# First-stage products on parts of the array, reordered last turns, and an end in halves, in a four-stage fp32 kernel

## The edit

The `w_c` and `gate` products are made in halves of 64 weight columns. c2q (attention weights times q) and q2c (batch weights times c) go from 128x128 products with block-diagonal operands to 64x64 ones on quarters of the array, each batch of a tile into its own PSUM bank; q2c's operand is then one column, copied at once. ScalarE loads its activation tables at set places. The three turns without an attention group get an order of their own. In `phase_c` the value projections of the last group move from the group before into its own slots, and the feed-forward part of the last group is made in two halves of two tiles, the first before the last tile's attention is done. The diff, cut:

```diff
@@ -195,33 +195,43 @@
                     yield from (("ct", a), ("qt", a))
                 if c is not None:
                     yield ("gate", c)
+                if a is None:
+                    yield from filled_last(b, c, d)
+                    continue
                 if d is not None:
                     yield ("down", d, 0)
-                if a is not None:
-                    yield ("s", a)
+                yield ("s", a)
                 if t == 0:
                     yield ("wl", 0)
                 if d is not None:
                     yield ("down", d, 1)
                 if c is not None:
                     yield ("sums", c)
-                if c == G - 1:
-                    yield ("totals", 0)
-                if a is not None:
-                    yield ("mrow", a)
+                yield ("mrow", a)
                 if b is not None:
                     yield ("z", b)
-                if a is not None:
-                    yield from (("at", a), ("bcol", a))
+                yield from (("at", a), ("bcol", a))
                 if c is not None:
                     yield from (("up", c, j) for j in range(SC // 2))
-                if a is not None:
-                    yield from (("c2q", a), ("q2c", a))
+                yield from (("c2q", a, 0), ("c2q", a, 1))
                 if c is not None:
                     yield from (("up", c, j) for j in range(SC // 2, SC))
                 if b is not None:
                     yield ("xt", b)
 
+
+        def filled_last(b, c, d):
+            if b is not None:
+                yield from (("z", b), ("sums", c), ("down", d, 0), ("down", d, 1))
+            elif c is not None:
+                yield from (("down", d, 0), ("sums", c), ("totals", 0), ("down", d, 1))
+            else:
+                yield from (("down", d, 0), ("down", d, 1))
+            if c is not None:
+                yield from (("up", c, j) for j in range(SC))
+            if b is not None:
+                yield ("xt", b)
+
         USES = list(filled())
...
@@ -429,15 +438,17 @@
 
             def take_a(g):
                 if g >= 1:
-                    act.wait_ge(full, full_at("c2q", g - 1))
+                    act.wait_ge(full, full_at("c2q", g - 1, 1))
                 act.wait_ge(full, full_at("at", g))
                 act.copy(a_t[:], bank("at", g)[:]).then_inc(at_ready, 1)
 
             def take_c2q(g):
                 if g >= 1:
                     act.wait_ge(full, full_at("z", g - 1))
-                act.wait_ge(full, full_at("c2q", g))
-                act.copy(c2q_t[:], bank("c2q", g)[:]).then_inc(c2q_ready, 1)
+                for b in range(NB):
+                    act.wait_ge(full, full_at("c2q", g, b))
+                    act.copy(c2q_t[:].rearrange("p (k b c) -> p k b c", b=NB, c=S)[:, :, b, :],
+                             bank("c2q", g, b)[:, 0:GT * S].rearrange("p (k c) -> p k c", c=S)).then_inc(c2q_ready, 1)
 
             def take_hidden(g, js):
...
             act.wait_ge(zeros_set, 1)
-            act.activation(warm[:], minus_half[:, 0:1], ACT.Exp)
+            load_table(ACT.Exp)
             normalise1(0)
             act.wait_ge(w_loaded, 48)
             for t in range(TURNS):
                 a, b, c, d = groups_of(t)
                 if a is not None:
                     take_c_and_q(a)
+                    load_table(ACT.Exp)
                 if t == 0:
                     act.wait_ge(full, full_at("wl", 0))
                     act.copy(wl_t[:].rearrange("p a b -> p (a b)"), bank("wl", 0)[:]).then_inc(wl_copied, 1)
@@ -472,16 +487,20 @@
                     if a + 1 < G:
                         normalise1(a + 1)
                     take_a(a)
+                    if c is not None:
+                        load_table(ACT.Gelu)
                 if c is not None:
                     take_hidden(c, range(SC // 2))
                 if a is not None:
                     take_c2q(a)
+                if a is None and b is not None:
+                    take_xn(b)
                 if c is not None:
                     take_hidden(c, range(SC // 2, SC))
                 if t == 0:
                     act.wait_ge(shared_loaded, 64)
                     act.copy(ws1_s.high[:], ws1[:]).then_inc(ws1_high, 1)
-                if b is not None:
+                if a is not None and b is not None:
                     take_xn(b)
             act.wait_ge(diff_ready, 1)
             act.activation(ratio[:], diff[:], ACT.Exp).then_inc(ratio_ready, 1)
...
@@ -656,11 +675,9 @@
 
             def spread_batches(g):
                 if g >= 1:
-                    dve.wait_ge(full, full_at("q2c", g - 1))
+                    dve.wait_ge(full, full_at("c2q", g - 1, 1))
                 dve.wait_ge(full, full_at("bcol", g))
-                for b in range(NB):
-                    h = slice(b * S, b * S + S)
-                    dve.tensor_copy(b_diag[h, :, b], bank("bcol", g)[h, 0:GT]).then_inc(bdiag_ready, 1)
+                dve.tensor_copy(b_col[:], bank("bcol", g)[:, 0:GT]).then_inc(bcol_ready, 1)
 
             def add_z(g):
                 dve.wait_ge(x_offset, g + 1)
@@ -682,11 +699,13 @@
             def weighted(g):
                 if g >= 1:
                     dve.wait_ge(full, full_at("z", g - 1))
-                dve.wait_ge(full, full_at("q2c", g))
-                dve.tensor_tensor(cq_t[:].rearrange("p (n c) -> p n c", c=S), c_t[g % 2][:].rearrange("p (n c) -> p n c", c=S),
-                                  bank("q2c", g)[:, 0:GT * NB].unsqueeze(2).to_broadcast([P, GT * NB, S]),
-                                  ALU.mult).then_inc(cq_ready, 1)
-                dve.wait_ge(c2q_ready, g + 1)
+
+                dve.wait_ge(c2q_ready, NB * (g + 1))
+                for b in range(NB):
+                    dve.tensor_tensor(cq_t[:].rearrange("p (k b c) -> p k b c", b=NB, c=S)[:, :, b, :],
+                                      c_t[g % 2][:].rearrange("p (k b c) -> p k b c", b=NB, c=S)[:, :, b, :],
+                                      bank("c2q", g, b)[:, GT * S:GT * S + GT].unsqueeze(2).to_broadcast([P, GT, S]),
+                                      ALU.mult).then_inc(cq_ready, 1)
                 dve.tensor_tensor(cc_t[:], c2q_t[:], c_t[g % 2][:], ALU.mult).then_inc(cc_ready, 1)
 
             def add_shared(g, half):
...
@@ -695,22 +714,42 @@
                 dve.tensor_tensor(x_g, x_g, bank("down", g, half)[:, 0:GT // 2 * D].rearrange("p (k d) -> p k d", d=D),
                                   ALU.add).then_inc(x_added, 1)
 
+            def finish_groups(b, c, d):
+
+                if c is not None:
+                    low_xn(c)
+                    slots(c)
+                if b is not None:
+                    add_z(b)
+                    statistics(b, mv2, var2, var2_ready)
+                add_shared(d, 0)
+                if c == G - 1:
+                    place_tiles()
+                if b is not None:
+                    normalise2(b)
+                add_shared(d, 1)
+                if b is not None:
+                    bias_experts()
+                if c == G - 1:
+                    compare_choices()
+                    place_rows()
...
@@ -719,29 +758,21 @@
                     add_shared(d, 0)
                 if c is not None:
                     slots(c)
-                if c == G - 1:
-                    add_shared(d, 1)
-                    place_tiles()
-                    compare_choices()
-                    place_rows()
-                if a is not None:
-                    shift_batches(a)
-                    attention_weights(a)
-                    batch_weights(a)
-                if d is not None and c != G - 1:
+                shift_batches(a)
+                attention_weights(a)
+                batch_weights(a)
+                if d is not None:
                     add_shared(d, 1)
                 if b is not None:
                     add_z(b)
-                if a is not None:
-                    spread_batches(a)
+                spread_batches(a)
                 if b is not None:
                     statistics(b, mv2, var2, var2_ready)
+                if t + 2 < G:
+                    statistics1(t + 2)
                 if b is not None:
                     normalise2(b)
-                if a is not None:
-                    weighted(a)
-                if t + 2 < G:
-                    statistics1(t + 2)
+                weighted(a)
                 if t == 0:
...
@@ -775,7 +806,10 @@
                 w = begin("s", g)
                 pe.wait_ge(ct_ready, 3 * g + 1)
                 for k in range(GT):
-                    pe.matmul(w[:, GT * S + k:GT * S + k + 1], c_t[g % 2][:, k * P:(k + 1) * P], w_c[:, 0:1], start=True, stop=True)
+                    for b in range(NB):
+                        o = k * P + b * S
+                        pe.matmul(w[b * S:b * S + S, GT * S + k:GT * S + k + 1], c_t[g % 2][:, o:o + S], w_c[:, 0:1],
```

(221 more changed lines are left out.)

32 lines of the change are left out of this document (10 added, 22 removed).

## The computation

```python
def _L0_xattn_ref(c, q, ...):            # c = layernorm(x), q = ctx_1024
    s = (c @ w_c + b_c)[:, :, None] + (q @ w_q + b_q)[:, None, :] + einsum('bcd,bqd,d->bcq', c, q, w_cq) + b_cq
    c2q_att = einsum('bcq,bqd->bcd', softmax(s, axis=2), q)
    b_att = softmax(max(s, axis=2), axis=1)
    q2c_att = einsum('bc,bcd->bd', b_att, c)[:, None, :]
    return concatenate([c, c2q_att, c * c2q_att, c * q2c_att], axis=-1) @ W_l.T + b_l
def _L0_ffn_ref(x, ...):                 # 8 experts, top 2, exact gelu, and a shared one
    combine = softmax weights of the top 2 of x @ gate_w + gate_b
    out = sum_e combine[:, e] * (gelu(x @ w1[e] + b1[e]) @ w2[e] + b2[e])
    return out + gelu(x @ ws1 + bs1) @ ws2 + bs2
def _L1_xattn_ref(x, ctx, mask, wq, wk, wv, wo):   # 16 heads of 64
    return softmax(q k^T / 8 + mask) v, then wo
def _L1_ffn_ref(x, w1, b1, w2, b2):
    return relu(x @ w1 + b1) @ w2 + b2             # 128 -> 512 -> 128
x = x + _L0_xattn_ref(_layernorm(x), ctx_1024); x = x + _L0_ffn_ref(_layernorm(x))
x = x + _L1_xattn_ref(_layernorm(x), ctx_1024, mask); x = x + _L1_ffn_ref(_layernorm(x))
```

## Baseline

| | us |
|---|---|
| median of 3 runs | 1360.03 (1357.98 to 1361.28) |
| profiled execution: its time / its span | 1360.98 / 1359.3 |
| busy over the span: PE, DVE, ACT, POOL | 1285.2, 997.3, 788.3, 526.2 |
| 150 to 250 us: PE, DVE, ACT, POOL busy; clock | 96.4, 85.2, 60.7, 63.3; 1.00 |
| 300 to 330 us: PE, DVE busy; clock | 23.4, 20.6; 0.89 |
| 330 to 350 us: PE, DVE busy; clock | 7.1, 9.0; 0.66 |
| 1280 to 1340 us (three stretches of 20): PE, DVE busy; clock | 47.6, 41.7; 1.00, 0.83, 0.97 |
| w_c products to w_c products, two turns running: starts | 263.25, 281.40 |
| one group's 16 score instructions: start, and start of what follows | 264.13, 264.74 |
| a last turn: 32 down instructions, start, duration | 314.39, 5.59 |

### Profiler output for the unedited kernel

The page is one execution under the profiler, slowest core; times in us unless marked ns, Lnnn a source line. Parts: engine busy times, 40 slices in busy tenths (PEclk is TensorE's granted clock), DMA queues, the critical chain, the costliest instruction groups (busy, mean ns, idle before and its releaser), DMA issues.

```text
span 1359.3 us, 41969 instructions
## 1 busy us (share of the span) xinstructions
PE 1285.2 (95%) x16208; PEld 1148.6 (84%) x16209; DVE 997.3 (73%) x2445; ACT 788.3 (58%) x1501; POOL 526.2 (39%) x557
## 2 busy tenths in 40 slices
PE   6999999995999999989999999999999999999976
PEld 5888888884899999977788888888888888888866
DVE  4788888876655555536787888788878887888673
ACT  3466655642655555555666666666667666766632
POOL 2466666655122122246435334533443344332000
PEclk9899999997999999998999999999999999999988
DMA  3124232211422222222101110111011101110000
GB/s 105 59 75 133 76 126 75 78 65 65 140 76 75 77 77 77 69 57 59 29 11 37 29 37 10 37 29 38 12 34 30 37 17 30 29 37 14 10 2 17
DMA packets 86511, 71.07 MB, mean 52 GB/s; under 512 B 25072, under 2 KB 73200, under 8 KB 86352
## 3 DMA queue, kind: packets, MB, share of 16 engines
q1 hardware_dynamic: 74752, 42.71, 10.9%
q0 software_dynamic: 11600, 26.10, 6.3%
HBM read 40.73 MB, written 28.05 MB: 51 GB/s over the span
## 4 chain that ended last, share of the span: by engine, by line
PE 54%; DVE 1%; issue 1%; ACT 1%; POOL 0%; DVEq 0%; ACTq 0%
PE c_ps_w L83 24%; PE c_ps_w L1597 9%; PE c_ps_s L1563 5%; PE c_ps_w L1586 5%; PE c_ps_w L1614 4%; PE c_ps_w L1572 4%; PE c_ps_w L1494 1%; DVE c_shifted L1975 0%; DVE c_shifted L1981 0%; DVE c_r_max L1980 0%; ACT c_o_t L1778 0%; ACT c_h_t L1793 0%; ACT c_q_t L1742 0%; ACT c_p_t L1771 0%; DVE c_xn_t_low L1900 0%
## 5 line engine op out<-in xcount | busy, mean ns | idle before, releaser
L1381 POOL DMA_INDIRECT c_back<-sorted_y,k_y_row_of x112 | 117.0, 1045 | 117.6 <-PE c_ps_w L1586 65.7
L1407 POOL TENSOR_TENSOR c_rstd<-c_var,c_minus_half 128x1 f32<-128x1 f32 x64 | 35.5, 554 | 322.3 <-DVE c_var L1958 322.1
L92 POOL DMA_INDIRECT sorted_x<-a_xn,f_slot_of x128 | 127.0, 992 | 72.3 <-issue 36.2
L1597 PEld LDWEIGHTS c_ps_w<-c_wo,c_o_t 128*128 128x128 f32 x1024 | 126.4, 198 | 20.8 <-ACT c_o_t L1778 9.5
L1597 PE MATMUL c_ps_w<-c_wo,c_o_t 128*128 128x128 f32 x1024 | 131.8, 284 | 8.6 <-ACT c_o_t L1778 8.6
L1139 PE MATMUL d_ps_y<-e_w_all,d_h_t 128*128 x1136 | 138.1, 275 | 0.3 <-ACT d_h_t L1088 0.3
L1139 PEld LDWEIGHTS d_ps_y<-e_w_all,d_h_t 128*128 128x128 f32 x1136 | 132.8, 192 | 0.5 <-issue 0.5
L1010 POOL DMA_DIRECT2D sorted_y<-d_y_rows x71 | 50.8, 716 | 207.3 <-DVE d_y_rows L1041 203.1
L1750 ACT ACTIVATE c_q_t<-c_ps_w 128x512 f32<-128x512 f32 x120 | 70.4, 603 | 83.3 <-PE c_ps_w L83 82.3
L1975 DVE TENSOR_TENSOR c_shifted<-c_ps_s,c_mask 128x1024 f32<-128x1024 f32 x64 | 78.3, 1224 | 54.7 <-PE c_ps_s L1563 54.1
L1088 ACT ACTIVATE d_h_t<-d_ps_h,d_biases 128x256 f32<-128x256 f32 x284 | 111.6, 477 | 2.1 <-PE d_ps_h L83 1.7
(11 more groups left out here) (260 smaller groups left out, 3648.7 us busy)
## 6 DMA issues: line engine op xcount, KB each, us to landing
d_x_rows<-sorted_x SPq DMA_DIRECT2D x71, 128.0 KB, 2.1
sorted_y<-d_y_rows POOLq DMA_DIRECT2D x71, 128.0 KB, 2.2
k_X<-in_x SPq DMA_DIRECT2D x16, 256.0 KB
a_q_rows<-in_ctx SPq DMA_DIRECT2D x16, 256.0 KB
ctx_cols<-a_q_t SPq DMA_DIRECT2D x16, 256.0 KB
k_ctx_raw<-ctx_cols SPq DMA_DIRECT2D x16, 256.0 KB, 3.9
out<-k_X SPq DMA_DIRECT2D x16, 256.0 KB, 3.3
sorted_x<-a_xn,f_slot_of POOLq DMA_INDIRECT x128
```

The lines of the kernel that those rows point to most:

```text
L92: pool.indirect_dma_start(out=sorted_x, out_offset=bass.IndirectOffsetOnAxis(ap=slot_of[:, choice, t:t + 1], axis=0), in_=xn2[:, k, :], in ...
L1381: pool.indirect_dma_start(out=(back_1 if g == 1 else back)[:, choice, k, :], out_offset=None, in_=sorted_y, in_offset=bass.IndirectOffsetO ...
L1597: last = pe.matmul(w[:, 0:D], o_t[:, j, :], wo[:, j, :], start=(j == 0), stop=(j == J - 1))
```

## Forecast, written ahead of the run

TensorE was taken to pace the first stage, busy 96.4 us of 100, VectorE next at 85.2. Gains of 14 + 4 + 7 = 25 us, less 2 for new waits, gave 1337 us, range 1325 to 1348.

## On the chip

New time over old: 0.9805, so faster.

The changed kernel takes 1333.55 us (median of 8 runs, 1331.55 to 1336.14) beside 1359.86 us before on the same chips (8 runs): ratio 0.9805, 95% interval 0.9791 to 0.9819, or 26.3 us less. The profiled execution has a span of 1331.9 us, 27.4 less than before.

A forecast was written before the change was run, and what follows sets the result against it.

The forecast's parts named there:

- 14 us from shorter products: First stage: shorter gate, w_c, c2q and q2c products save 17 us, counted as 14, 0.9 from each of 16 turns.
- 4 from the last turns: Last turns of the first stage: half of 5.6 us of down products before the last sums, and earlier z, give 4 us.
- 7 from the end: End of the kernel: halved up and down, smaller transposes and copies, and moved value products together save 7 us.
- 2 for new waits: Whole kernel: 2 us of the summed 25 us gain are kept back for new waits.
- The reason given for the price: First-stage products streaming one to eight columns cost the load of 128 weight columns; w_c and gate should fall to about 12.3 us.
- The rule on shared rows: c2q and q2c on quarters: every second instruction keeps its rows, so between 18 and 38 ns each, 14 us per group.
- should keep up: First stage: VectorE, busy 85.2 us of 100, loses one small copy, gains one operation and keeps pace with TensorE.
- the filled wait: First stage: VectorE's statistics now fill its wait for the root, helping it keep up; no gain of its own was counted.
- The tables: First stage: activation tables, loaded during waits, leave the path from scores to weights; no size given.
- The moved value products: Last group's values move from a full stage into slots where TensorE is busy 82%, saving 3 us.
- Halving up and down: Behind the last tile: halving saves 4.7 us, smaller transposes and copies 0.8, less 1.5 of first-half work outside waits.
- The slow way: Quarters don't overlap, 48 ns each; VectorE delayed 1 us a turn and end gains lost: about 1366 us.

## Afterwards

### Why the prediction came out right, and what in it was wrong

The forecast was 1337 us, in a range of 1325 to 1348, as a sum of 14 us from shorter products, 4 from the last turns and 7 from the end, less 2 for new waits. Measured: 1333.55 us beside 1359.86. The main cause of the gain is the first stage, whose turns went from 18.14 to 17.10 us. Two things did this. VectorE computes the next group's statistics while it waits for the root that GpSimd takes: with all products wide again, a turn took 17.67 us, so the new order is worth 0.47 us of it. And TensorE's four narrow product groups got 1.13 us a turn shorter, of which the turn kept 0.57. The second needs the first: with the products narrow and VectorE's statistics at their old place, turns took 18.3 or 19.6 us.

The mechanism of the forecast, narrow products on the pacing engine, is thus half of the gain in a turn. That the total came within 4 us is in part luck. The products gave 3.5 us less than forecast and the last turns 2.8 less. VectorE's new order, which had no term, gave 5.8 (with wide products the last c2q starts at 285.8 us, before at 291.5), the end gave 2.7 more than forecast, and the 2 us kept back for new waits weren't needed. These errors nearly cancel.

**The products are worth 10.5 us, not 14.** With all four groups wide again, and all else as changed, the kernel took 1344.1 us and the expert stage began 10.5 us later. The forecast took 14 from 17 us of busy time; the busy time of the four fell by 24.2 us. So the totals were too small a forecast for the busy time and too large a one for the time: with w_c and gate alone wide, a turn paid 0.25 us for 0.70 us of products.

**The reason given for the price was incomplete.** The forecast said that products which stream few columns cost the load of 128 weight columns. What they stream matters little indeed: w_c with one column and c2q with 128 both took 0.88 us for 8 instructions, 110 ns each. But in halves there are twice the instructions with half the columns, so just as many weight columns are loaded, and w_c takes 0.49 us, 31 ns an instruction. The page "TensorE: Matmul & The Clock Gate" of the Trainium skill, under "LDWEIGHTS (loading the stationary operand)", says that a load goes by its columns and that one of 32 rows takes as long as one of 128. By that alone the halves would have gained nothing; no run here varies the rows alone. The instructions on two halves of the array follow each other 31 ns apart and those on four quarters 16, which fits two and four that overlap. The forecast had the right number because it read it from the score products, which already ran on halves (38 ns from start to start).

**The rule on shared rows was wrong.** The forecast put c2q between 18 and 38 ns an instruction, because every second one keeps the rows of the one before. c2q takes 0.51 us for 32, 16 ns, as little as the third stage's value products (1.09 us for 64 from start to start), of which each changes both rows and columns. q2c takes 0.69 to 0.75 us for 32 in most turns, more than c2q, and saved only some 0.06 us a turn. It is not the single column that costs this: in the last turn with an attention group the same 32 instructions take 0.53 us. The page "TensorEngine Tiling (Array Packing)" of the Trainium skill, under "Instruction Overhead", says that one column has the same latency as 60, and the 0.53 us beside c2q's 0.51 agree. Under "Key Properties" it says that a change of tiling mode drains the engine. No run prices that here, and it isn't what makes q2c slow in the other turns, for the same full-size products follow it in the last one. What does is open.

**VectorE "should keep up" was the step that could have failed.** It was read from busy time (85.2 of 100 us) and not from its waits. In a turn of the kernel before, VectorE was busy 15.4 us and waited 1.3 for the root and 0.6 for the scores; the other 0.8 us of the 18.14 are small gaps between its operations. Only the wait for the scores gets shorter when TensorE gets faster, so there was no room for a turn of 17.1. The forecast named the filled wait, but put its worth at nothing. With the statistics alone put back to their old place, and all products narrow, the kernel took 1353.8 us, 20.3 more than the changed one. There VectorE came late to the scores' maxima, the transposition of the maxima waited 1.5 us a turn, and in six turns of ten TensorE's clock then fell to 1.2 GHz for some 3 us. The last c2q started at 296.2 us, 4.7 later than in the kernel before, where this wait was 0.45 us a turn. So the shorter products without the new order made the first stage longer and not shorter (VectorE's weighted operands, two operations that wait for ScalarE's copies, were the changed kernel's too; no run parts them). Why the wait grew from 0.45 to 1.5 us is only in part known: with the statistics back, VectorE also starts on the scores later than its own last operation explains.

**The tables were worth nothing.** The forecast said that the activation tables, loaded during waits, leave the path from scores to weights. They do, but with each table loaded at its first use again the kernel took 1333.2 us. In that kernel a load stands before the exponential of the scores in 13 turns. The path ends at a transposition which stands behind 3.6 us of z products on TensorE, so 1.3 us more on it is hidden. The page "ScalarE: Activation LUTs" of the Trainium skill, under "What ACT_TABLE_LOAD costs", gives 1283 ns for the load and about 2.66 us with the drain. The traces of the two kernels have 28 loads of 1.28 us each in the first stage, and the next operation starts 0.01 us behind one: no drain shows there.

**The last turns gave 1 to 2 us, not 4.** The expert stage came 17.7 us earlier, of which 16.5 were there at the last c2q; the totals of the last group came 18.3 us earlier. So 1.9 us were won up to the totals, and 0.6 of them lost again on the way to the experts. The down products did in part leave the way of the last sums, but the 16 that still stand before them took 3.75 us, where 32 had taken 5.59: 234 ns an instruction at a granted clock of 0.50, where it had been 175 at 0.67. This term of the sum was mis-sized, 4 for 1.2 us.

**The end gave 9.7 us, not 7, and about 3 of them can't be traced to the change.** The moved value products were put at 3 us, and that is what they gave. With them back in the group before, four full slots took 44.6 us in place of 40.5, three of the last slots 30.2 in place of 30.0, and the last one 1.4 us less (18.2 in place of 19.6), which makes 2.9 net. The forecast called the last slots 82% busy; that is one stretch of 20 us, all three make 79%. Halving up and down, put at 4 us net, gave 3.3 us behind the last tile: up fell from 5.49 to 2.54 us plus 0.97 of waiting for the activations, but down only from 3.96 us for 32 instructions to 3.77 for 16, at a clock of 0.97 before and 0.50 after. This is not a property of the halves. Eight traces have this end, and in four of them, the one without the set tables among others, the same 16 instructions took 2.04 us; what follows the last tile was then 4.6 us shorter than before. No run undid the halves alone. The rest lies elsewhere: 1.5 us of the gain were there before tile 56, where the change touches nothing (the first four slots took 48.8 us in the trace before and 46.2 to 47.2 in others), and 1.5 us came from tile 60 to 63 with the values moved or not, where the clock was 0.89 before and 0.94 after.

**The slow way didn't occur.** It took 48 ns an instruction for the quarters; they ran at 16. Its sum also falls short of its own terms: 15 us more for c2q and q2c, less some 9 for w_c and the gate, give 1366 us only if the 1 us a turn of VectorE's delay is left out.

### What to carry to other kernels

Before work is taken from the busiest engine, add up a turn of the second busiest with its waits, in program order, and not its busy share: 85% busy was full here. Move independent work into its longest wait first, then shorten the products. Here the first alone gave 0.47 us a turn and both together 1.04, and without the first the second was a loss. Small products gain when they are spread over halves or quarters of the array, even though that loads as many weight columns or more. A hole in TensorE's work costs its length and in some turns some of the clock too, and a difference of 1 or 2 us between two single traces may be no more than where the clock fell.

### What the runs showed of the hardware that was not expected

- 64x64 products on quarters run at 16 ns an instruction also where two that follow each other share their rows. With one column in place of 64 they took 17 ns in one turn and 22 to 23 in most, counted to the start of the full-size product behind them.
- A hole of 1.5 us in each turn was followed by half clock for about 3 us in some turns and in others not (turns of 19.6 and 18.3 us), at the same work.
- The last 16 down products, behind the same 0.97 us gap, ran at half clock (3.77 us) in four traces and at full clock (2.04 us) in four others, with the same code for the third stage up to the values of the last group.
- VectorE's comparison of the ranks with 2 (128x32) takes 197 ns on average in the changed kernel; before it took 417 in most turns, with the same operands. No run isolates the cause.
- With the statistics back, VectorE's first operation on the scores starts 1.3 us after its last one and 2 us after the scores' end, just when down products end for which it doesn't wait in the program; in the changed kernel the gap is 0.7 us. What holds it there stays open.
